# x added into the output banks by TensorE, in f32 identity products, in place of GpSimd's adds

## The edit

x is no longer added by GpSimd. Each of the four output banks starts with one f32 product of the identity matrix with two tiles of x (128 x 512); the constant part follows as two products of 256 columns, in place of one of 512 columns (half of them zeros) and one of 256. The zeros and their memset go. VectorE's `add_second` waits for ScalarE's scaling directly.

```diff
@@ constants, VectorE
-        cb_wide = qT[0:KCAT, D + 3 * P:D + 5 * P].bitcast(BF16)
-        cb_split = cb_wide[:, 0:D]
+        cb_split = qT[0:KCAT, D + 3 * P:D + 4 * P].bitcast(BF16)
...
-                nc.vector.memset(cb_wide[:, D:2 * D], 0.0).then_inc(cb_ready, 1)
@@ GpSimd, at its end
-            for q in range(T // 2):
-                wait(first_scaled, q + 1)
-                nc.gpsimd.tensor_tensor(out=y_in[:, 2 * q:2 * q + 2, :], in0=y_in[:, 2 * q:2 * q + 2, :],
-                                        in1=xs[:, 2 * q:2 * q + 2, :], op=ALU.add).then_inc(first_added, 1)
@@ VectorE
             def add_second(q):
-                dve.wait_ge(first_added, q + 1)
+                dve.wait_ge(first_scaled, q + 1)
@@ TensorE
             def constants_of(q):
                 t = 2 * q
-                mm(bank[OUT_BANK[q]][:, :], catT[:, P * t:P * t + P], cb_wide, start=True, stop=False)
-                mm(bank[OUT_BANK[q]][:, D:2 * D], catT[:, P * t + P:P * t + 2 * P], cb_split, start=False, stop=False)
+                mm(bank[OUT_BANK[q]][:, :], ident, xs[:, t:t + 2, :].rearrange("p t n -> p (t n)"), start=True, stop=False)
+                for n in range(2):
+                    mm(bank[OUT_BANK[q]][:, D * n:D * n + D], catT[:, P * (t + n):P * (t + n) + P], cb_split, start=False,
+                       stop=False)
...
             def first_constants():
-                pe.wait_ge(cb_ready, 2)
+                pe.wait_ge(cb_ready, 1)
```

More of the change, by code:

```diff
@@ L267, in flamingo_moe_kernel @@
         high_y, low_y = [[sem(f"{n}_y{u}") for u in range(2)] for n in ("high", "low")]
-        first_scaled, first_added, both_added, all_added = [
-            sem(n) for n in ("first_scaled", "first_added", "both_added", "all_added")]
+        first_scaled, both_added, all_added = [
+            sem(n) for n in ("first_scaled", "both_added", "all_added")]
         in_y = [[sem(f"in_y{k}_{q}") for q in range(T // 2)] for k in range(TOPK)]
```

## The program it belongs to

```python
# x (4, 256, 256), ctx (4, 256, 128), all f32; 1024 tokens of 256 features
x = x + tanh(g_xattn) * xattn(layernorm(x), ctx, Wq, bq, Wk, bk)   # softmax((ctx Wq'+bq)(ctx Wk'+bk)') applied to layernorm(x)
h = layernorm(x)
probs = softmax(gelu(h @ rw1) @ rw2)          # 8 experts
wgt, idx = top_k(probs, 2)
for e in range(8):
    Ye = gelu(h @ w1[e] + b1[e]) @ w2[e] + b2[e]   # tokens that chose e
    Ce = gelu(b1[e]) @ w2[e] + b2[e]               # all other tokens
    out += sum_k active(e, k) * wgt[..., k] * where(idx[..., k] == e, Ye, Ce)
x = x + tanh(g_ffn) * out
```

## Baseline

| | |
|---|---|
| median of 3 runs | 177.32 us (176.44 to 177.82) |
| the profiled execution | 177.72 us, span 175.9 us |
| mean granted TensorE clock | 0.984 |
| TensorE matmul busy | 156.2 us (89%) |
| VectorE busy | 120.6 us (69%) |
| ScalarE busy | 120.1 us (68%) |
| GpSimd busy | 108.1 us (61%) |

### Its profile

The page is one execution under the profiler, slowest core; times in us unless marked ns, Lnnn a source line. Parts: engine busy times, 40 slices in busy tenths (PEclk is TensorE's granted clock), DMA queues, the critical chain, the costliest instruction groups (busy, mean ns, idle before and its releaser), DMA issues.

```text
span 175.9 us, 5178 instructions
## 1 busy us (share of the span) xinstructions
PE 156.2 (89%) x1729; PEld 132.8 (75%) x1730; DVE 120.6 (69%) x303; ACT 120.1 (68%) x283; POOL 108.1 (61%) x158
## 2 busy tenths in 40 slices
PE   6889999988659999799988999999999999989940
PEld 2348975943249999698977898999999998978830
DVE  2487799978857868999997335465557657432494
ACT  3496865796848999999994376475655756458700
POOL 0089964499846999398896427644477486320830
PEclk9999999999978999999999999999999999999997
DMA  5999952099699749985906845675558754606706
GB/s 168 411 344 370 371 172 91 4 312 309 237 284 293 273 181 350 316 213 181 319 33 236 322 182 182 272 291 227 184 209 302 268 227 168 250 3 197 279 10 239
DMA packets 20501, 40.80 MB, mean 232 GB/s; under 512 B 2581, under 2 KB 11263, under 8 KB 20482
## 3 DMA queue, kind: packets, MB, share of 16 engines
q1 hardware_dynamic: 17664, 34.24, 55.4%
q0 software_dynamic: 1936, 4.73, 8.4%
q10 hardware_dynamic: 882, 1.58, 2.4%
HBM read 24.79 MB, written 4.60 MB: 167 GB/s over the span
## 4 chain that ended last, share of the span: by engine, by line
PE 43%; POOL 24%; issue 12%; DVE 8%; DMA 7%; ACT 1%; SPq 1%; DVEq 1%; POOLq 0%
POOL w_lo L446 14%; PE bank L1406 5%; PE bank L1419 5%; PE bank L1415 5%; PE bank L1416 5%; PE bank L1407 5%; PE bank L1408 5%; POOL probT L474 3%; DMA w_hi<-y_table 3%; DMA probT<-x_table,gidx 3%; PE bank L1249 3%; POOL y_table L493 2%; POOL probT L459 2%; PE bank L1265 2%; PE bank L1282 2%
## 5 line engine op out<-in xcount | busy, mean ns | idle before, releaser
L687 ACT ACTIVATE bank<-bank,b1T 128x128 f32<-128x128 f32 x152 | 42.3, 343 | 27.1 <-PE bank L1408 23.8
L1419 PE MATMUL bank<-w_hi,lnT 128*128 (+1 forms) x152 | 41.4, 273 | 0.0
L1415 PE MATMUL bank<-w_hi,cf 128*128 (+1 forms) x152 | 41.4, 273 | 0.0
L1416 PE MATMUL bank<-w_lo,cf 128*128 (+1 forms) x152 | 41.4, 273 | 0.0
L446 POOL TENSOR_TENSOR w_lo<-stage,w_hi 128x256 bf16<-128x256 f32 x48 | 37.6, 816 | 0.4
L1038 DVE TENSOR_TENSOR lnT<-bank,cf 128x512 bf16<-128x512 f32 x38 | 26.1, 687 | 16.0 <-ACT cf L694 14.9
L574 ACT ACTIVATE w_hi<-stage 128x1024 f16<-128x1024 f32 x28 | 28.9, 1049 | 5.0 <-DMA stage<-in_w 5.0
L1406 PE MATMUL bank<-cfT,stage 128*128 128x128 f16 x176 | 30.7, 219 | 1.1 <-issue 0.8
L1408 PE MATMUL bank<-cfT,stage 128*128 128x128 f16 x176 | 30.7, 219 | 0.0
L1407 PE MATMUL bank<-cfT,stage 128*128 128x128 bf16 x176 | 30.7, 219 | 0.0
L1406 PE MATMUL bank<-cfT,w_hi 128*128 128x128 f16 x128 | 23.6, 226 | 3.4 <-DVE lnT L1038 1.5
(11 more groups left out here) (220 smaller groups left out, 330.6 us busy)
## 6 DMA issues: line engine op xcount, KB each, us to landing
stage<-in_w SPq DMA_DIRECT2D x32, 512.0 KB, 5.3
stage<-w_hi SPq DMA_DIRECT2D x11, 512.0 KB
stage<-w_lo SPq DMA_DIRECT2D x11, 512.0 KB
xs<-in_x SPq DMA_DIRECT2D x2, 512.0 KB, 5.4
stage<-y_table SPq DMA_DIRECT2D x4, 256.0 KB, 3.5
w_hi<-y_table SPq DMA_DIRECT2D x4, 256.0 KB, 6.2
out<-stage SPq DMA_DIRECT2D x4, 256.0 KB, 2.1
cfT<-in_ctx_turned ACTq DMA_DIRECT2D x2, 256.0 KB, 4.0
```

What stands on the lines that cost most here:

```text
L687: last = nc.scalar.activation(h, h, ACT.Gelu, bias=bias)
L1415: mm(o, h_hi[:, u, c, :], w2_hi[:, ex, 1, c, :], start=(c == 0), stop=False)
L1416: mm(o, h_hi[:, u, c, :], w2_lo[:, ex, 1, c, :], start=False, stop=False)
L1419: last = mm(o, h_lo[:, u, c, :], w2_hi[:, ex, 1, c, :], start=False, stop=(c == HC - 1))
```

## Timing with the edit

Change in run time: +0.38%.

The changed kernel takes 177.89 us (median of 42 runs, 176.79 to 179.59), the kernel before 177.39 us beside it (42 runs, 176.30 to 179.23). The ratio is 1.0038, 95% interval 1.0021 to 1.0056: 0.67 us slower, 0.37 to 0.99 us. The two medians are 0.50 us apart; the ratio is formed without the few slow runs, and the text goes by it.

A forecast was written before the change was run, and what follows sets the result against it. TensorE's products were taken to arrive last, with VectorE's fixed order behind them: 0.75 us later, less the memset's 0.17 us, net about 0.6 us longer. Forecast 177.8 us, between 176.7 and 178.9.

The forecast's parts named there:

- VectorE is late beside GpSimd, and TensorE idles for it: Last twelve microseconds: VectorE runs late during GpSimd's adds; TensorE idles 0.88 us before its last sixteen products, for VectorE's split at L1196.
- VectorE's adds wait behind each of GpSimd's: Last twelve microseconds: VectorE's add of the second expert's rows waits behind each GpSimd add of x, 5.31 us for four tiles.
- An f32 product of 512 columns costs about 0.9 us: TensorE, constants: two f32 instructions per product, about 0.9 us; a call takes 1.12 us in place of 0.33.
- There is no idle time on TensorE to hide the products in: TensorE: four calls add 3.15 us; first sixteen owner products move from 165.25 to 168.4, last sixteen from 168.04 to 170.15.
- VectorE's order is then fixed: VectorE, from about 170.6: bank add 0.65, last pair of scaled adds 0.87, three bank adds 1.87 us.
- the prediction's 174.0 us: Predicted end of VectorE's last bank add, about 174.0, against 173.27 before.
- The memset gives back 0.17 us: The memset that goes lay on the chain with 0.17 us, which was taken off the predicted loss.
- the 0.75 us: Predicted delay of the end of VectorE's last bank add against 173.27, before the memset is taken off.
- the 0.6 us on record: Predicted net loss of the whole change, about 0.6 us, with the memset's 0.17 us taken off.
- the way to no loss: TensorE: f32 product hides weight loads, costs only 0.6 us; VectorE ends at 172.9, time 176.8 us; no chance of its own.

## Looking back

### Why the prediction was right

The prediction was 177.8 us, 0.5 us above the 177.32 us then known of the kernel before; 177.89 us was measured.

Main cause of the measured outcome (0.67 us slower, ratio 1.0038): the gain from taking GpSimd off VectorE's back was spent, and more, on TensorE. With x added by nobody the kernel took 176.00 us, ratio 0.992, and the stretch from TensorE's first constants to VectorE's last bank add was 10.73 us, against 11.95 us with GpSimd's adds and 12.68 us with TensorE's products. So GpSimd's adds cost 1.22 us and TensorE's products cost 1.95 us; the difference is 0.73 us. By the ratios of the times alone the two are 1.4 us and 2.1 us.

Step by step:

- VectorE is late beside GpSimd, and TensorE idles for it: right. In the kernel before, the first pair of `add_second` took 1.98 us; in the changed kernel it took 0.88 us. So the low part of the last block's result came only at 167.42 us, and TensorE stood idle for 0.88 us waiting for it; in the changed kernel there is no such gap. The timeline of the kernel before, VectorE:

```profile
165.51 1.98 DVE L1203 SCALAR_TENSOR_TENSOR stage<-w_hi,wk,stage 128x256 f32<-128x256 f32 x2 [2.34 <-DMA w_hi<-y_table]
167.42 0.47 DVE L1196 SCALAR_TENSOR_TENSOR lnx<-bank,w_slot,lnx 128x256 bf16<-128x256 f32 x1
167.82 2.27 DVE L1203 SCALAR_TENSOR_TENSOR stage<-w_hi,wk,stage 128x256 f32<-128x256 f32 x4
```

  The prediction also said that VectorE's adds wait behind each of GpSimd's. That reading was wrong, though its sum doesn't use it: each of GpSimd's four results was there before VectorE came to it (the last at 168.62 us, wanted at 170.61 us). What slows VectorE is GpSimd's work at the same time. With GpSimd adding x to itself, and VectorE waiting for none of it, the first pair still took 2.41 us. The single adds of the kernel before, VectorE, then GpSimd:

```profile
165.51 0.57 DVE L1203 SCALAR_TENSOR_TENSOR stage<-w_hi,wk,stage 128x256 f32<-128x256 f32 x1 [2.34 <-DMA w_hi<-y_table]
166.01 1.48 DVE L1203 SCALAR_TENSOR_TENSOR stage<-w_hi,wk,stage 128x256 f32<-128x256 f32 x1
167.82 1.08 DVE L1203 SCALAR_TENSOR_TENSOR stage<-w_hi,wk,stage 128x256 f32<-128x256 f32 x1
...
164.54 1.27 POOL L562 TENSOR_TENSOR stage<-stage,xs 128x512 f32<-128x512 f32 x1
165.77 1.44 POOL L562 TENSOR_TENSOR stage<-stage,xs 128x512 f32<-128x512 f32 x1
167.18 1.44 POOL L562 TENSOR_TENSOR stage<-stage,xs 128x512 f32<-128x512 f32 x1
```

  Each slowed add of VectorE ends 0.27 or 0.28 us after one of GpSimd's: 166.08 after 165.81, 167.49 after 167.21, 168.90 after 168.62 us. The Trainium skill, SBUF — State Buffer, "Who interferes with whom", says that VectorE and GpSimd share one pair of ports under an exclusive lock, and counts (in the part on the two sides of the memory) VectorE operations with two inputs in SBUF among those that contend for it with a GpSimd operation that reads SBUF; whichever starts first holds it to its end. The traces agree: `add_second`, both of whose tensors lie in SBUF, went up to 1.48 us from 0.47 us, while the low part at 167.42 us, which reads a PSUM bank and one SBUF tensor, took 0.47 us in the middle of GpSimd's last add and 0.48 us without GpSimd.

- An f32 product of 512 columns costs about 0.9 us: right, it was 0.86 us (160.03 to 160.89 us), where one bf16 product of 512 columns had moved the start of the next by 0.22 us. A call of the constants took 1.08 us (160.03 to 161.11 us), for the predicted 1.12 us. The Trainium skill, FP8 and Floating Point Precision, "TensorE Precision Notes", gives true f32 four passes through the array; the trace agrees, 0.86 being 3.9 times 0.22.

- There is no idle time on TensorE to hide the products in: right. The first 16 products that place the last blocks started 6.95 us after the constants (predicted 7.08), the last 16 at 8.69 us (predicted 8.83), and VectorE began its first bank add at 9.40 us (bank predicted full at about 9.3). A call of the constants had grown from 0.33 to 1.08 us, so four of them added 3.00 us. VectorE came to its first bank add 9.40 us after the constants, against 7.46 us with x added by nobody, so 1.94 us of the 3.00 us were paid; the rest went into time in which the first bank had stood ready before VectorE came. With each product run twice the last bank add came 3.43 us later, for 3.44 us of added products.

- VectorE's order is then fixed: a bank add, the last pair of scaled adds, three bank adds: right, and it carries the loss. The end came 12.68 us after the constants, which is what the prediction's 174.0 us means. To the hundredth this is luck: VectorE began its bank add 0.12 us later than the sum has it, and the steps from there took 3.28 us, not 3.39. VectorE stood idle for 1.85 us with the last pair of scaled adds still to do. With that pair moved ahead of the first bank add, the last bank add ended 11.88 us after the constants, 0.80 us earlier. TensorE's lateness and this order are both needed for the 0.73 us. The time of that run (ratio 1.0015, 0.9986 to 1.0045) agrees but does not prove it.

- The memset gives back 0.17 us: wrong in size. From step to step around it, 0.80 us became 0.78 us, so it gave 0.02 us. The step behind it started 0.14 us later for it, but took 0.17 us and not 0.29 us. Besides, the 0.75 us that the prediction takes from its own numbers is a slip: 174.0 - 173.27 is 0.73 us, which is what the traces show from the constants on. Less the 0.02 us, which lie ahead of the constants, it is 0.71 us; the 0.6 us on record was below that for the memset. And the 177.8 us on record is 0.1 us below 177.32 + 0.6. All this is small beside the interval of the measured difference (0.37 to 0.99 us).

- An f32 product may cost only 0.6 us among bf16 ones, the way to no loss: it didn't happen; its two weight loads were hidden behind other products, but its columns still took 0.86 us.

What is not settled: how near the 1.22 us are. In the kernel before VectorE's first pair starts when the rows of the second choice have landed, 4.19 us after the constants; with x added by nobody this was 3.88 us, and 0.71 us more went into waiting for the next rows. So this distance rests in part on how these transfers fell in one execution, and its agreement with the times to less than 0.1 us is partly luck. Nor is it settled why the profiled execution of the changed kernel reached its constants 1.29 us earlier than the one of before; 1.27 us of that are there ahead of all that the change touches.

### What to carry to other kernels

Work that moves from a helper engine costs, on an engine that arrives last or comes to do so by it, all that goes beyond its slack, and it gains only what the helper was holding up: price both sides before moving it (here 1.95 us against 1.22 us). An f32 product on TensorE that only adds a tensor is dear, 0.86 us for 128 by 512 here; put it, if at all, where TensorE waits. A helper can also cost time while nobody waits for its results: look at how long the other engine's instructions last beside it. After such a move look at what stands behind the new wait: an engine idle for 1.85 us with ready work queued behind the wait has an order made for the old timing.

### What the runs showed of the hardware

- Two f32 adds on VectorE with both tensors in SBUF took 0.88 us with GpSimd idle, and 1.98 to 2.41 us beside GpSimd's f32 adds. Each slowed add of VectorE ended 0.27 or 0.28 us after an add of GpSimd, in the kernel before (three) and with GpSimd adding x to itself (two, 166.24 after 165.96 us and 167.42 after 167.14 us). GpSimd was slowed too, by 0.17 or 0.18 us: its add of 128 by 512 that followed one which a VectorE add had met took 1.44 us, the others 1.26 and 1.27 us; with a tile added to itself it was 1.21 us against 1.03 us.
- An f32 product of 128 by 512 on TensorE, two instructions, took 0.86 us from start to start, a bf16 product of 512 columns 0.22 us, both at a granted clock of 1.00; the two weight loads of the f32 product, 0.19 us each, ran beside other products.
- Removing a memset of 0.17 us from a chain of VectorE steps made the chain 0.02 us shorter: the step behind it took 0.29 us without it and 0.17 us with it.
- With the four products doubled, the issue of the last store took 1.86 us instead of 0.33 us, and the stores landed up to 4.2 us after their issue instead of 2.3 us. That execution shows 11 packets on the instruction queue instead of 10. Whether the code being longer is the cause was not tried.
